# A ternary-weight feed-forward and per-token attention layer: four weight buffers for q, k, v, three for the abs pass, and h loads ahead of x loads where the outer step changes

### What does this kernel compute?

```python
def ref(x, Wq, Wk, Wv, Wo, w1, w2, w3):           # x (2, 8192, 2048), Wq..Wo (2048, 2048), w1, w2 (5632, 2048), w3 (2048, 5632)
    def attn(x):
        q, k, v = ((x @ W.T).reshape(B, S, 16, 128) for W in (Wq, Wk, Wv))
        scores = jnp.einsum('bshd,bsgd->bshg', q, k) / math.sqrt(128)   # over the heads of one token
        out = jnp.einsum('bshg,bsgd->bshd', softmax(scores), v).reshape(B, S, 2048)
        return out @ Wo.T
    def quantize(w):
        gamma = jnp.mean(jnp.abs(w))
        return jnp.clip(jnp.round(w / (gamma + 1e-8)), -1.0, 1.0)
    def ffn(x):
        hidden = sigmoid(x @ quantize(w1).T) * (x @ quantize(w2).T)
        return hidden @ quantize(w3).T
    xn = layernorm(x)
    return x + attn(xn) * silu(ffn(xn))
```

### Which lines change?

- The q, k and v weights use four buffers: `wf[0..1]` and two more, which lie in `xr` (`wfe`, for the first units) and then in the room of the layer norm and of two `ab` buffers (`wfl`). A weight load waits for the buffer of four loads before, in place of two.
- The abs pass has three buffers `ab` of the same size in place of five.
- At the start only `ones` is loaded ahead of the weights; the other constants are issued after four SyncE tasks, and TensorE's first statistics wait for `ones` alone.
- Keys of weight loads never fall, and from the g and u stage on they stand 14 slots ahead of use in place of 6.
- The late part of the w3 pass alternates between two `we` buffers (three in all), and `wo`, `rb`, `ss`, `l8` and `xx` are placed anew.
- The first h loads (`rl`, outer step 0) have other keys. The x loads and s loads have new keys: in the last sub-step of an outer step they stand behind the h loads of the next outer step, where three of the four stood ahead of the last of them. There are seven x buffers and eight s buffers in place of six each.

```diff
--- before.py
+++ after.py
@@ -116,7 +116,7 @@
             pi = len(self.preps)
             self.preps.append((ui, pc))
             if z < 0:
-                w += [(-100, ("p", pi, 0)), (-100, ("p", pi, 1))]
+                w += [(-94, ("p", pi, 0)), (-94, ("p", pi, 1))]
                 continue
             single = len(units[ui - 1][2]) == 1
             dstep = units[ui][0] in "qkvo"
@@ -131,7 +131,7 @@
                 b = (6, 7, 8, 9, 10)
                 for k in range(5):
                     dve[z + b[k]].append(("sum", pi, k - 1))
-            w += [(z + a[0] - 6, ("p", pi, 0)), (z + a[1] - 6, ("p", pi, 1))]
+            w += [(z + a[0], ("p", pi, 0)), (z + a[1], ("p", pi, 1))]
 
         self.nab = 88
         s0 = 7 * 2 * N0SINGLE + 4
@@ -148,7 +148,7 @@
         for k in range(44):
             at = z0 + 28 * (k // 6) + (0, 7, 12, 14, 21, 26)[k % 6]
             act[at].append(("a3", k))
-            w.append((at - 6, ("a", k)))
+            w.append((at, ("a", k)))
         self.gam3_at = z0 + 28 * 7 + 10
         e0 = z0 + 28 * 8
         for k in range(44):
@@ -157,7 +157,7 @@
                 at = 7 * self.o0 + 7 * (k - NPRE) + 6
                 sp.append((max(at - 14, 7 * self.o0), ("we", k)))
             else:
-                w.append((at - 6, ("e", k)))
+                w.append((at, ("e", k)))
             act[at].append(("ec", k))
             dve[at + 1].append(("el", k))
             for q in range(4):
@@ -255,10 +255,9 @@
             for k in range(4):
                 dve[7 * o0 + (-3, -3, -1, -1)[k] if s == 0 else 7 * o0 + 3 + k].append(("ats", s, k))
 
-        sp.append((7 * o0 + 20.1, ("rl", 0, 0)))
+        for q in range(3):
+            sp.append((7 * (d0 - 4) + 0.5, ("rl", 0, q)))
         sp.append((7 * (d0 - 2) + 0.1, ("rl", 0, 3)))
-        sp.append((7 * (d0 - 2) + 0.1, ("rl", 0, 2)))
-        sp.append((7 * (d0 - 2) + 0.1, ("rl", 0, 1)))
         for q, a in enumerate((1, 2, 3, 5)):
             dve[7 * (d0 - 1) + a].append(("en", 0, q))
         for k in range(1, 7):
@@ -273,7 +272,9 @@
             sp.append((7 * (n - 1) if n > d0 else 7 * (d0 - 2) + 0.2, ("l8", n)))
         self.oblk = [(n, c) for n in range(d0, self.nsub) if self.subs[n][2] in QUAD for c in (0, 1, 3, 2)]
         for i, (n, c) in enumerate(self.oblk):
-            at = 7 * n + (2.1, 2.6, 2.7, 8.1)[i % 4]
+            at = 7 * n + (1.2, 2.3, 3.2, 3.3)[i % 4]
+            if n % 4 == (d0 + 3) % 4:
+                at = 7 * n + (3.1, 3.2, 3.3, 3.4)[i % 4]
             sp.append((at, ("x", i)))
             sp.append((at, ("s", i)))
         w.sort(key=lambda x: x[0])
@@ -283,8 +284,10 @@
             self.pv0.append(c)
             c += 4 if units[ui][0] in "qkvo" else 5
         self.pv0.append(c)
+        key = -100
         for i, (at, x) in enumerate(w):
-            sp.append((at, ("w", i)))
+            key = max(key, at - (14 if at >= 7 * self.gv0 + 8 else 6))
+            sp.append((key, ("w", i)))
         sp.sort(key=lambda x: x[0])
 
 
@@ -331,12 +334,12 @@
     sq = [atk(f"sq{i}", 144 + 2 * i, [128, 2, 512], BF16) for i in range(2)]
     st0 = atk("st0", 148, [128, 512], F32)
     st1 = atk("st1", 150, [128, 512], F32)
-    NAB = 5
+    NAB = 3
     ab = [atk(f"ab{i}", 112 + 8 * i, [128, 2048], F32) for i in range(NAB)]
 
     thb = atk("thb", 112, [128, 8, 512], F16)
     kg = atk("kg", 120, [128, 16, 128], BF16)
-    we = [atk(f"we{i}", o, [128, 7, 896], BF16) for i, o in enumerate((124, 85.75))]
+    we = [atk(f"we{i}", o, [128, 7, 896], BF16) for i, o in enumerate((124, 72, 84.25))]
     hxa = atk("hxa", 136.25, [128, 3, 512], F16)
     blk = {k: atk(f"blk{k}", 139.5 + 4 * i, [128, 128, 16], BF16) for i, k in enumerate("qv")}
     kraw = atk("kraw", 147.5, [128, 64, 16], BF16)
@@ -364,18 +367,20 @@
     eb = atk("eb", B + 52, [128, 4, 128], BF16)
     tt = atk("tt", B + 53, [128, 1024], BF16)
     hxb = atk("hxb", B + 52, [128, 3, 512], F16)
+    wfe = [atk(f"wfe{i}", 88 + 8 * i, [128, 2, 1024], F32) for i in range(2)]
+    wfl = [atk(f"wfl{i}", 136 + 8 * i, [128, 2, 1024], F32) for i in range(2)]
     wfi = [atk(f"wfi{i}", B + 8 + 8 * i, [128, 4096], I16) for i in range(2)]
-    wo = [atk(f"wo{i}", 67 + 8 * i, [128, 2048], F32) for i in range(2)]
-    woi = [atk(f"woi{i}", 67 + 8 * i, [128, 4096], I16) for i in range(2)]
-
-    rb = [atk(f"rb{i}", o, [128, 11, 512], F16) for i, o in enumerate((56, 67, 78, B + 24, 120, 109, 98))]
+    wo = [atk(f"wo{i}", 56 + 8 * i, [128, 2048], F32) for i in range(2)]
+    woi = [atk(f"woi{i}", 56 + 8 * i, [128, 4096], I16) for i in range(2)]
+
+    rb = [atk(f"rb{i}", o, [128, 11, 512], F16) for i, o in enumerate((56, 67, 78, B + 23.625, 120, 109, 98))]
     rb2 = [rb[2], atk("rb2b", 131, [128, 11, 512], F16)]
     accA = atk("accA", 0, [128, 16, 512], F32)
     accB = [atk(f"accB{i}", 32 + 8 * i if i < 3 else 142, [128, 4, 512], F32) for i in range(4)]
     ys = [atk("ys0", 89, [128, 4, 512], F32), atk("ys1", B, [128, 4, 512], F32)]
-    ss = [atk(f"ss{i}", 150 + i if i < 4 else B + 31 + i, [128, 512], BF16) for i in range(6)]
-    l8 = [atk(f"l8_{i}", B + o, [128, 11, 7, 128], F8) for i, o in enumerate((8, 38))]
-    xx = [atk(f"xx{i}", B + (17.625 + 2 * i if i < 3 else 41.625 + 2 * i), [128, 512], F32) for i in range(6)]
+    ss = [atk(f"ss{i}", o, [128, 512], BF16) for i, o in enumerate((150, 151, 152, 153, B + 34.625, B + 35.625, B + 54.25, 97))]
+    l8 = [atk(f"l8_{i}", B + o, [128, 11, 7, 128], F8) for i, o in enumerate((8, 36.625))]
+    xx = [atk(f"xx{i}", B + (17.625 + 2 * i if i < 3 else 40.25 + 2 * i), [128, 512], F32) for i in range(7)]
 
     stack = contextlib.ExitStack()
     bank = [stack.enter_context(nc.psum_tensor(f"bank{i}", [128, 512], F32)) for i in range(8)]
@@ -383,12 +388,13 @@
     def sem(name):
         return stack.enter_context(nc.semaphore(name))
 
-    s_const, s_eps = sem("const"), sem("eps")
+    s_one, s_const, s_eps = sem("one"), sem("const"), sem("eps")
     s_xl = [[sem(f"xl{i}_{q}") for q in range(4)] for i in range(2)]
     s_sq, s_stp = sem("sq"), sem("stp")
     s_vs, s_as = sem("vs"), sem("asx")
     s_nd, s_np, s_ts = sem("nd"), sem("np"), sem("ts")
     s_w = [sem(f"w{i}") for i in range(2)]
+    s_w4 = [sem(f"wq{i}") for i in range(4)]
     s_ab = [sem(f"ab{i}") for i in range(NAB)]
     s_abd, s_a3d = sem("abd"), sem("a3d")
     s_g = sem("g")
...
@@ -444,8 +450,21 @@
     def lbufi(pi):
         return lbi[pl.lidx[preps[pi][0]] % 2]
 
+    NQ = 2 * pl.nqkv_units
+
+    def w_at(i):
+        if i >= NQ or i % 4 < 2:
+            return wf[i % 2]
+        return wfe[i % 2] if i < 8 else wfl[i % 2]
+
+    def w_landed(e, i):
+        if i < NQ:
+            e.wait_ge(s_w4[i % 4], 16 * (i // 4 + 1))
+        else:
+            e.wait_ge(s_w[i % 2], 16 * ((i - NQ) // 2 + 1))
+
     def wbuf(x):
-        return wf[w_idx[x] % 2]
+        return w_at(w_idx[x])
 
     def right(k, q):
         return rb2[k % 2] if q == 2 else rb[q]
@@ -462,14 +481,18 @@
 
 
     def sync_program(e):
-        for dst, src in ((id_sb, d_id), (mkl, d_mkl), (mkr, d_mkr), (ones, d_ones), (onef, d_onef)):
-            e.dma_start(out=dst[:], in_=src).then_inc(s_const, 16)
+        e.dma_start(out=ones[:], in_=d_ones).then_inc(s_one, 16)
 
         def wait_w_free(i):
 
-            if i < 2:
+            if i in (10, 11):
+                e.wait_ge(s_nd, 2 * NDVEP * 4)
+                e.wait_ge(s_np, 2 * NPOOLP * 4)
+                e.wait_ge(s_as, 12)
+            back = 4 if i < NQ + 2 else 2
+            if i < back:
                 return
-            x = pl.wstream[i - 2]
+            x = pl.wstream[i - back]
             if x[0] == "a":
                 e.wait_ge(s_a3d, x[1] + 1)
             elif x[0] == "e":
@@ -479,7 +502,11 @@
                 if dense(x[1]):
                     e.wait_ge(s_pv, pl.pv0[x[1]] + 4)
 
-        for _, task in pl.sp:
+        consts = ((id_sb, d_id), (mkl, d_mkl), (mkr, d_mkr), (onef, d_onef))
+        for no, (_, task) in enumerate(pl.sp):
+            if no == 4:
+                for dst, src in consts:
+                    e.dma_start(out=dst[:], in_=src).then_inc(s_const, 16)
             if task[0] == "w":
                 i = task[1]
                 x = pl.wstream[i]
@@ -491,8 +518,8 @@
                 pi, half = x[1], x[2]
                 kind, j, _ss = units[preps[pi][0]]
                 step = 22 if kind in "gu" else 8
-                e.dma_start(out=wf[i % 2][:], in_=d_w[kind][j + step * half].rearrange(
-                    "p (a k) -> p a k", a=2)).then_inc(s_w[i % 2], 16)
+                e.dma_start(out=w_at(i)[:], in_=d_w[kind][j + step * half].rearrange(
+                    "p (a k) -> p a k", a=2)).then_inc(s_w4[i % 4] if i < NQ else s_w[i % 2], 16)
             elif task[0] == "ab":
                 k = task[1]
                 if k >= NAB:
@@ -526,8 +553,10 @@
                     for i in range(2):
                         e.wait_ge(s_hst[i], 32 * 22)
```

(57 more changed lines are left out.)

### What did one profiled run look like?

How to read it: one execution, slowest core, us unless ns; L and a number is a source line. 1 busy time by engine, 2 the same in 40 slices (tenths; PEclk the granted TensorE clock), 3 DMA queues, 4 the chain that set the end, 5 groups by cost and what they waited for, 6 DMA issues and landing times.

```text
span 2861.6 us, 38919 instructions; the slowest of 8 cores (2823.5 to 2861.6 us)
## 1 busy us (share of the span) xinstructions
PE 2521.8 (88%) x11888; PEld 1134.0 (40%) x11888; DVE 1764.3 (62%) x2573; ACT 1283.3 (45%) x1915; POOL 616.8 (22%) x600
## 2 busy tenths in 40 slices
PE   4668999999999899999898998999978999799777
PEld 1223444343444444444344443444433444344333
DVE  5764434443465666587777887786667537436757
ACT  4323556565476667655555555555323212011211
POOL 3320101010111111112221222110111102335435
PEclk8889999999999999999999999999989999899888
DMA  7436999999577788667776776765677547646886
GB/s 140 87 136 227 314 323 313 317 316 317 177 239 234 234 254 259 210 215 205 209 213 196 221 214 195 216 203 169 219 230 235 185 156 236 192 152 219 234 246 177
DMA packets 164507, 632.24 MB, mean 221 GB/s; under 512 B 15568, under 2 KB 71504, under 8 KB 117712
## 3 DMA queue, kind: packets, MB, share of 16 engines
q1 hardware_dynamic: 111248, 453.36, 49.6%
q0 software_dynamic: 53056, 176.38, 22.7%
HBM read 503.66 MB, written 134.41 MB: 223 GB/s over the span
## 4 chain that ended last, share of the span: by engine, by line
PE 42%; DMA 23%; DVE 14%; issue 11%; ACT 6%; POOL 2%; SPq 1%; DVEq 1%; ACTq 0%; POOLq 0%
PE bank L790 40%; DMA wf<-w 5%; DMA d_w3p<-we 4%; DMA wf<-wk 4%; DMA rb<-d_h 3%; DMA wf<-wv 2%; ACT lbi L1227 2%; DMA wf<-wq 2%; DVE lb L942 1%; DMA out<-xx 1%; DVE we L1114 1%; POOL xx L689 1%; DVE we L1118 1%; ACT wfi L1289 1%; DMA d_h<-hxa 1%
## 5 line engine op out<-in xcount | busy, mean ns | idle before, releaser
L790 PE MATMUL bank<-xr,lb 128*128 128x512 f16 x7616 | 1730.2, 386 | 127.5 <-DVE lb L942 68.2
L790 PEld LDWEIGHTS bank<-xr,lb 128*128 128x128 bf16 x7616 | 744.2, 99 | 1026.6 <-issue 212.9
L790 PE MATMUL bank<-rb,l 128*128 128x512 f16 x2024 | 450.8, 384 | 63.6 <-DMA rb<-d_h 57.9
L1237 ACT COPY sn<-bank 128x512 f32<-128x512 f32 x180 | 105.6, 587 | 500.5 <-PE bank L790 500.1
L790 PEld LDWEIGHTS bank<-rb,l 128*128 128x128 fp8e4 x2024 | 198.9, 99 | 313.3 <-issue 84.2
L988 DVE TENSOR_TENSOR sn<-sn,bank 128x512 f32<-128x512 f32 x180 | 123.3, 685 | 259.8 <-ACT sn L1247 259.2
L790 PE MATMUL bank<-aop,lb 128*128 128x512 bf16 x896 | 208.0, 394 | 36.1 <-DVE cbb L990 22.4
L1242 ACT COPY sn<-bank 128x512 f32<-128x512 f32 x180 | 105.7, 587 | 291.0 <-PE bank L790 288.1
L1247 ACT COPY sn<-bank 128x512 f32<-128x512 f32 x180 | 105.3, 585 | 248.5 <-PE bank L790 248.2
L1227 ACT ACTIVATE lbi<-wf,sml 128x2048 int16<-128x2048 f32 x88 | 175.5, 2005 | 23.1 <-DMA wf<-w 23.1
L1271 ACT ACTIVATE ab<-ab 128x2048 f32<-128x2048 f32 x88 | 168.4, 1914 | 0.0
(11 more groups left out here) (126 smaller groups left out, 2788.2 us busy)
## 6 DMA issues: line engine op xcount, KB each, us to landing
wf<-w SPq DMA_DIRECT2D x165, 1024.0 KB, 6.8
ab<-w SPq DMA_DIRECT2D x88, 1024.0 KB, 12.3
rb<-d_h SPq DMA_DIRECT2D x25, 1408.0 KB, 12.2
d_w3p<-we POOLq DMA_DIRECT2D x44, 784.0 KB, 7.1
l<-d_w3p SPq DMA_DIRECT2D x28, 1232.0 KB, 7.9
wf<-wq SPq DMA_DIRECT2D x24, 1024.0 KB, 9.3
d_h<-cbh POOLq DMA_DIRECT2D x44, 512.0 KB, 5.6
wf<-wk SPq DMA_DIRECT2D x16, 1024.0 KB, 12.7
```

The costliest lines, as they stand in the source:

```text
L790: m_ = e.matmul(out=bank[bank_no][:], lhsT=lt, rhs=rt, start=(i == 0 and pos not in (4, 5)), stop=(i == nk - 1), skip_group_check=True)
L1237: e.copy(out=sn[0][:], in_=bank[0][:]).then_inc(s_snap, 1)
```

### How long did it take before?

| | |
|---|---|
| time, median of 3 runs | 2842.68 us (2841.26 to 2851.36) |
| the profiled execution | 2863.09 us, span of its slowest core 2861.6 us (cores 2823.5 to 2861.6) |
| mean granted TensorE clock of the cores | 0.954 to 0.960 |
| busy: PE, PEld, DVE, ACT, POOL | 2521.8, 1134.0, 1764.3, 1283.3, 616.8 us |
| moved by DMA | 632.24 MB, mean 221 GB/s |

### Did it help?

New time over old: 1.0243, so slower.

The changed kernel takes 2918.35 us (median of 3 runs; 2842.68 before): 1.0243 times the time before, 95% interval 1.0184 to 1.0301. It is slower, by 1.8 to 3.0%. The profiled execution has a span of 2916.8 us on its slowest core, 55.2 us above that of before (2861.6 us, an execution that lay 20 us above its median). The ratios rest on fast runs alone, as the cores of one die had a lower granted clock in one of the changed kernel's three runs (3177.64 us, clock 0.80) and in some runs of the other kernels; the profiled run with a single late `we` buffer is one of these (0.937 against 0.958), so it is read by stretches on a core of the other die.

The account below looks back on a forecast made before the run. The prediction took full DMA engines to bound 288 to 720 us, where nothing could be won. Its terms: 2842.7 - 28 + 3 + 9 - 43 = 2784 us, range 2752 to 2820.

Parts of the forecast that it names:

- The abs stretch: From 288 to 720 us: DMA engines full with the same bytes, nothing to win; later weight loads add 9 us.
- strongest way to the other side: Abs-pass weight loads block VectorE and ScalarE (16 times 5 us), output chain held 15 us: near 2870 us; slower 0.04.
- The first stretch: First 340 us: four weight buffers take off 28 us; weight loads sharing with x loads lose 3 us.
- the third buffer of the w3 pass: Late w3 pass: the added buffer touches waits of VectorE only, 0 us.
- The last product: Last product: h loads ahead of x loads shrink late waits to about 1 us each, 43 us off.

### Why was the prediction wrong?

The forecast was 2784 us, faster; the kernel took 2918 us.

**The abs stretch, the step that failed.** The prediction held that from 288 to 720 us the DMA engines are full with the same bytes in both kernels, so that this stretch could hardly change, and gave 9 us for weight loads that go out later, as SyncE's queue would run two abs tiles less ahead. It measured +120.5 us (first to last abs tile 465.6 us before, 586.1 us after), and this is the main cause of the slowdown. SyncE issues all loads in one order, and each abs load waits until ScalarE has freed an abs buffer. So the number of abs buffers sets how far ahead of ScalarE's pass over the abs tiles the whole queue runs, the weight loads in it included: with five, a weight load went out early enough; with three it went out only when ScalarE was close to needing it, landed 11 to 15 us later in two turns read from the trace, and ScalarE stood at its cast, so that neither PSUM banks were drained nor abs buffers freed. The four weight buffers were free and did not help, as the load stood behind an abs load and not behind a buffer of its own. Two runs show it from both sides. The kernel before with three abs buffers in place of five, and nothing else changed, took 2969.6 us (1.0429 times before), with 106.7 us of the loss in this stretch. The changed kernel, still with three, but with the weight loads moved ahead of the abs loads in the queue, took 2816.3 us (0.9867), its abs stretch 477.6 us, with the DMA engines 0.99 busy from 300 to 700 us, where without that move they were 0.75 busy. With two weight and five abs buffers put back the changed kernel took 2803.6 us (0.9838).

The mistake was to read a share of 0.99 as a bound that the change cannot move. It was the result of a queue that ran far enough ahead: the same bytes then took 120 us longer, and the share fell to 0.75 and the rate to 244 GB/s. The profile before held the warning. From 288 to 720 us SyncE stood 320.1 us for abs buffers against 57.6 us for weight buffers: the resource that the queue waited for most was the one that the change cut. The prediction did name the mechanism, in its 9 us and in its strongest way to the other side (later weight loads that block ScalarE and VectorE, 5 us in each of 16 units), and the 5 us are near the 5 to 7 us a unit read from the trace, over 18 units; it gave a slower kernel a chance of 0.04 because it took the full DMA engines to be the limit. The Trainium skill, Perfetto Trace Analysis, section Optimization Strategy, says that consistent bubbles can mean that there is too little memory for the next tile (buffer count, tile sizes). The trace agrees as to the bubble, one in each unit; but with three buffers kept and only the order changed the time fell by 102 us, so here the count mattered through the order of the queue for nearly all of it.

**The first stretch, right in direction, too large, and its reading only in part right.** The prediction took off 28 us for weights that are in place and added 3 us for x loads that share the DMA engines. The first abs tile starts 19.0 us earlier (15.0 by the medians over the cores). The cost of sharing is seen in the chain: the x load that starts it takes 28.04 us in place of 23.81, and the first product matmul starts at 61.5 us, against 57.2 before and 54.7 with two weight buffers put back. The wait at which the 28 us were aimed, TensorE's for the last sum of a weight block, was 56.5 us of the span's 69.1 in the first 340 us and fell only to 45.6; where the rest of the gain comes from was not followed. And the gain is not kept: the kernel with four weight buffers, three abs buffers and the weight loads moved ahead starts g and u at 755.2 us, the one with two weight and five abs buffers at 756.1 us. Both keep the DMA engines 0.98 to 0.99 busy from 300 to 700 us, the first at 308 GB/s and the second at 322. No run had four weight and five abs buffers, so what the earlier start would be worth by itself stays open.

**The o product, a gain that was missed.** The prediction gave 0 for the third buffer of the w3 pass, since only VectorE waited for the stores. The stretch fell by 26.6 us (243.8 to 217.2): TensorE's waits in it by 18.6 us (36.1 to 17.5), the other 8.0 us being its busy time (208.0 to 200.0) at a granted clock of 0.95 in place of 0.93. With two weight and five abs buffers and the late part on one `we` buffer again it took 250.2 us in place of 215.5, with 47.0 us of VectorE standing at stores; the combines that TensorE needs stand behind those waits in VectorE's own order.

**The last product, right in mechanism, a third to a half in size.** The prediction took off 43 us for h loads that no longer queue behind x loads. The stretch fell by 14.3 us in the changed kernel (540.5 to 526.2) and by 21.2 us with the buffers of q, k, v put back (519.3); that kernel with the x and s loads at their old place in the queue took 540.1 us. TensorE's wait for h loads fell by 30.0 us, from 57.9 to 27.9, and not by the 43 forecast (of the 57.9 us, 56.7 had stood at three late changes of outer step, and the forecast that these would shrink to about 1 us each would by itself have been 54 us less). In the chain the h loads go out at once, but those at the late changes take 17 to 24 us in flight, as such loads did before (17 to 20 us), where the undisturbed ones of before took 12. And of the 30.0 us about half came back elsewhere: 8.2 us at the load of the left blocks, which an x load that waits for an output store now holds up, 3.0 us at the sums of h blocks (5.7 to 8.7) and 4.6 us as longer busy time of TensorE (477.6 to 482.2).

With the buffers of q, k, v put back the kernel took 2803.6 us, near what the terms left in the sum give for it (2842.7 - 43 = 2800 us). That is luck: in the profiled executions the 43 us of the last product were 21.2, and the o product, put at 0, gave 28.4.

### What carries over to other kernels?

Where one engine issues several streams of loads in one order, the stream with the fewest free buffers sets how early all the others go out; before taking buffers from a stream, look at which wait the issuing engine stands in most, and put the loads that must not be late ahead of it. A DMA share near 1 says that the DMA engines are a limit now, not that they stay the only one: ask what keeps the queue that far ahead. And a wait of an engine off the path counts if work that another engine needs stands behind it in its own order.

### What did the hardware show besides?

- The time of a load went with how full the DMA engines were: the 1 MB abs load took 12.1 us (median, 288 to 720 us) at a DMA share of 0.99 before, 14.2 us at 0.99 with three abs buffers and the weight loads moved ahead, and 7.4 us at 0.75 in the changed kernel. So the shorter latency of a starved queue hides part of its own cause. By the Trainium skill, DMA: Bandwidth & Descriptors, section Issuing engines are not separate DMA queues, all issuers' transfers share the same 16 DMA engines and interleave; the trace agrees, as the first x loads, issued by GpSimd, took 28.04 us in place of 23.81 us once SyncE issued two more weight loads beside them (28.18 us in the kernel with the weight loads moved ahead, which issues as many).
- Part of the loss is TensorE's clock. From 300 to 700 us the granted clock was 0.98 before and 0.90 in the changed kernel, between the levels of 1.2 and 2.4 GHz, with TensorE busy 377 us before and 315 us after, in short pieces with gaps between; in the whole kernel the 7616 matmuls on `xr` took 390 ns in the mean in place of 386 ns, 1756.8 us of busy time in place of 1730.2.
